# A decoder kernel: context turned before the tokens, wider column sums, and ten turns of the unit matrix ahead of five waits

### What is the reference?

```python
# x: (4, 256, 256)   ctx_2048: (4, 256, 256)
# 1. gated recurrence
q = silu(x @ Wq1 @ Wq2); f = sigmoid(x @ Wk1 @ Wk2); v = x @ Wv
h = scan(a=f, b=(1 - f) * v)                     # along the 256 tokens
out = q * h
out = out * rsqrt(mean(out * out) + EPS) * norm_w
x = x + out @ Wo
# 2. four experts chosen by token id, whose three weights are all ctx_2048
g = silu(x @ ctx[e].T); u = x @ ctx[e].T; y = (g * u) @ ctx[e].T
# 3. ternary linear; 4. causal attention with 16 heads, then @ w_out.T
# 5. fp8-rounded attention, 8 groups x 2 heads of 128, to itself and to the context
cat = concatenate([core, xout]); catq = fp8(cat / proj_smooth)
x = x + (catq @ wproj.T) * (proj_in_scale * proj_w_scale)
# 6. router, 128 experts as mixtures of 8 basis experts (w_gate, w_up, w_down), one shared expert
```

### Which lines change?

- The context is loaded as four DMAs of its own semaphores, ahead of the first weights; it is turned before the tokens of the first half, and ScalarE takes it in that order.
- The load of the token ids moves behind x's second half.
- The sums of squares are products with 128 columns of ones in place of one; VectorE copies one column in 128.
- Ten turns of the unit matrix are put ahead of five waits: before the two "Q" turns of tokens, the second attention output product, the values of item 4 and the first output item. They write into the bank of the product that follows.
- The loads of `w_up` and `w_down` move one slot later, with a semaphore of their own.

```diff
+SPARE_TURNS = 10
...
+    take(*[("ctx", n) for n in range(NE)])
     take(("xT", "R", 0, 0), ("xT", "R", 0, 1))
-    take(*[("ctx", n) for n in range(NE)])
...
                 sp.dma_start(x[0], c.x_in[0]).then_inc(x_loaded[0], 16)
-                sp.dma_start(c.tok_rows[:], c.tok_in).then_inc(token_loaded, 16)
+                for n in range(NE):
+                    sp.dma_start(raw[:, n], a["ctx_2048"][n].rearrange("(r p) i -> p r i", p=P)).then_inc(ctx_loaded[n], 16)
                 sp.dma_start(c.w_q1, whole("L0_attn_Wq1")).then_inc(w1_loaded, 16)
                 sp.dma_start(c.w_k1, whole("L0_attn_Wk1")).then_inc(w1_loaded, 16)
-                sp.dma_start(raw[:, 0:4], a["ctx_2048"].rearrange("e (r p) i -> p e r i", p=P)).then_inc(ctx_loaded, 16)
...
                 sp.dma_start(x[1], c.x_in[1]).then_inc(x_loaded[1], 16)
+                sp.dma_start(c.tok_rows[:], c.tok_in).then_inc(token_loaded, 16)
...
                         for tile, src in late:
                             sp.dma_start(tile, src).then_inc(late_loaded, 16)
+                    if o.n == LATE_SLOT + 1:
+                        for tile, src in late_up:
+                            sp.dma_start(tile, src).then_inc(up_loaded, 16)
...
+                def keep_busy(bank, count):
+
+                    for i in range(count):
+                        pe.transpose(c.ps[:, bank, i % 4 * P:(i % 4 + 1) * P], c.ident[:], c.ident[:])
+
                 def turn_tokens(stage, h, tokens, count):
+                    if stage == "Q":
+                        keep_busy(fills.claim(pe, ("xT", stage, h, 0)), SPARE_TURNS)
                     pe.wait_ge(normed[h], count)
...
                 def context():
-                    pe.wait_ge(ctx_loaded, 16)
                     for n in range(NE):
+                        pe.wait_ge(ctx_loaded[n], 16)
                         turn_square(("ctx", n), raw[:, n])
...
                 def recur_in(h):
-                    turn_tokens("R", h, xn[h], normed_count("R"))
                     if h == 0:
                         context()
+                    turn_tokens("R", h, xn[h], normed_count("R"))
...
-                            last = pe.matmul(c.ps[:, bank, t:t + 1], square[h][f][:, t * P:(t + 1) * P], c.ones[:, 0:1],
+                            last = pe.matmul(c.ps[:, bank, t * P:(t + 1) * P], square[h][f][:, t * P:(t + 1) * P], c.ones[:],
                                              start=f == 0, stop=f == NF - 1)
...
                 def heads_out(h):
+                    if h == 1:
+                        keep_busy(fills.claim(pe, ("Yc", h, 0)), SPARE_TURNS)
                     pe.wait_ge(heads_ready, 4 * h + 4)
...
                         bank = fills.bank(name) if t else fills.claim(pe, name)
+                        if t == 0 and o.n == 4:
+                            keep_busy(bank, SPARE_TURNS)
                         last = product(bank, t * W_WIDTH, 3, t)
...
                 def output_item(o):
+                    if o.n == 4:
+                        keep_busy(fills.claim(pe, ("slot", o.n, ADD)), SPARE_TURNS)
                     pe.wait_ge(cat_ready, o.n - 3)
...
                 def mix_basis(h, t):
+                    if h == 0 and t == 0:
+                        pe.wait_ge(up_loaded, 16 * len(late_up))
...
-                take_tokens("R", 0)
                 for n in range(NE):
                     take_square(("ctx", n), c.ctxT[:, n])
+                take_tokens("R", 0)
...
-                    fills.drain(v.tensor_copy(c.sums[:, h, :], c.ps[:, bank, 0:HT]), ("sum", h))
+                    fills.drain(v.tensor_copy(c.sums[:, h, :], c.ps[:, bank, :].rearrange("p (t n) -> p t n", n=P)[:, :, 0]), ("sum", h))
...
-        c.ones = sb("ones", P, 2)
+        c.ones = sb("ones", P, P)
```

More of the change, by code:

```diff
@@ L426, in front_stage @@
         w1_loaded, w2_loaded, wo_loaded = st.sem("w1_loaded"), st.sem("w2_loaded"), st.sem("wo_loaded")
-        ctx_loaded, tern_loaded = st.sem("ctx_loaded"), st.sem("tern_loaded")
+        ctx_loaded, tern_loaded = [st.sem(f"ctx_loaded{n}") for n in range(NE)], st.sem("tern_loaded")
         proj_loaded, out_loaded = st.sem("proj_loaded"), st.sem("out_loaded")
@@ L444, in front_stage @@
         raw_loaded, hi_ready = st.sem("raw_loaded"), st.sem("hi_ready")
-        late_loaded, shared_loaded = st.sem("late_loaded"), st.sem("shared_loaded")
+        late_loaded, up_loaded, shared_loaded = st.sem("late_loaded"), st.sem("up_loaded"), st.sem("shared_loaded")
         raw_p_loaded, raw_kv_loaded = st.sem("raw_p_loaded"), st.sem("raw_kv_loaded")
@@ L485, in front_stage @@
         late = [(c.w_router, a["L1_ffn_w_router"].rearrange("(k p) n -> p k n", p=P)),
-                (c.w_gate, a["L1_ffn_w_gate"].rearrange("(k p) n -> p k n", p=P)),
-                (c.w_up, a["L1_ffn_w_up"].rearrange("(k p) n -> p k n", p=P)),
-                (c.w_down, a["L1_ffn_w_down"])]
+                (c.w_gate, a["L1_ffn_w_gate"].rearrange("(k p) n -> p k n", p=P))]
+        late_up = [(c.w_up, a["L1_ffn_w_up"].rearrange("(k p) n -> p k n", p=P)), (c.w_down, a["L1_ffn_w_down"])]
         late_shared = [(c.w_sgate, a["L1_ffn_shared_w_gate"].rearrange("(k p) n -> p k n", p=P)),
@@ L627, in _ @@
                 sp.wait_ge(late_loaded, 16 * len(late))
+                sp.wait_ge(up_loaded, 16 * len(late_up))
                 sp.wait_ge(shared_loaded, 16 * len(late_shared))
```

### Where does the old version spend its time?

The page is one execution under the profiler, slowest core; times in us unless marked ns, Lnnn a source line. Parts: engine busy times, 40 slices in busy tenths (PEclk is TensorE's granted clock), DMA queues, the critical chain, the costliest instruction groups (busy, mean ns, idle before and its releaser), DMA issues.

```text
span 924.3 us, 14815 instructions
## 1 busy us (share of the span) xinstructions
PE 857.9 (93%) x4742; PEld 637.8 (69%) x4742; DVE 702.9 (76%) x1573; ACT 563.3 (61%) x2045; POOL 133.7 (14%) x183
## 2 busy tenths in 40 slices
PE   5999999999887788999999999999999999899997
PEld 3656566656656666888787887878788787655554
DVE  3683553565777888888889898888988888897853
ACT  3542324575563966877778786877778687652311
POOL 3001020200001212212212121121212121100000
PEclk9999999899979998999999999999999999999999
DMA  7001000000100133242343343333332225420000
GB/s 235 1 0 57 1 0 1 1 2 1 54 6 23 58 79 81 70 106 67 78 109 100 72 123 72 86 86 81 89 87 75 69 69 165 109 71 21 1 23 23
DMA packets 63949, 56.72 MB, mean 61 GB/s; under 512 B 11073, under 2 KB 62850, under 8 KB 63874
## 3 DMA queue, kind: packets, MB, share of 16 engines
q1 hardware_dynamic: 63776, 55.76, 22.9%
q10 hardware_dynamic: 98, 0.03, 0.0%
HBM read 21.15 MB, written 1.05 MB: 24 GB/s over the span
## 4 chain that ended last, share of the span: by engine, by line
PE 66%; DVE 14%; ACT 7%; SPq 5%; issue 4%; DMA 2%; POOL 1%; DVEq 0%
PE ps L948 11%; PE ps L961 9%; PE ps L890 6%; SPq L589 5%; PE ps L976 4%; PE ps L1034 4%; PE ps L915 4%; PE ps L935 3%; PE ps L744 3%; PE ps L734 2%; PE ps L757 2%; ACT group_squares L1301 2%; PE ps L853 2%; PE ps L796 2%; PE ps L722 2%
## 5 line engine op out<-in xcount | busy, mean ns | idle before, releaser
L1359 ACT ACTIVATE group_probs<-ps,score_bias 128x256 f32<-128x256 f32 x256 | 117.4, 485 | 51.0 <-DVE score_bias L1789 51.0
L1789 DVE TENSOR_REDUCE score_bias<-ps 128x2 f32<-128x512 f32 x128 | 87.0, 690 | 40.9 <-PE ps L961 40.7
L961 PE MATMUL ps<-group_kT,group_qT 128*128 128x256 f32 x512 | 115.8, 379 | 0.6 <-ACT group_qT L1325 0.6
L961 PEld LDWEIGHTS ps<-group_kT,group_qT 128*128 128x128 f32 x512 | 97.1, 190 | 26.9 <-issue 8.4
L1301 ACT ACTIVATE group_squares<-ps 128x128 f32<-128x128 f32 x384 | 105.7, 347 | 9.4 <-PE ps L890 9.0
L1301 ACT ACTIVATION_READ_ACCUMULATOR group_squares<-ps 128x1 f32 x384 | 97.9, 280 | 0.0
L1347 ACT ACTIVATE group_cat_y<-ps,vec_inv 128x256 bf16<-128x256 f32 x128 | 53.9, 474 | 60.1 <-PE ps L948 57.1
L2133 POOL TENSOR_TENSOR head_rstd<-head_sum,minus_half 128x7 f32<-128x7 f32 (+1 forms) x64 | 86.8, 1356 | 5.3
L890 PE MATMUL ps<-group_w_hi,front_xq 128*128 128x256 f32 x256 | 74.1, 317 | 0.0
L2132 POOL TENSOR_SCALAR head_sum<-head_sum 128x7 f32<-128x7 f32 (+1 forms) x64 | 13.8, 215 | 415.3 <-ACT group_values_x L1316 415.2
L1800 DVE TENSOR_SCALAR group_probs<-group_probs,score_inv 128x256 f32<-128x256 f32 x256 | 72.7, 347 | 0.2
(11 more groups left out here) (294 smaller groups left out, 1947.2 us busy)
## 6 DMA issues: line engine op xcount, KB each, us to landing
second<-laid SPq DMA_DIRECT2D x256, 64.0 KB, 2.0
group_probsT<-front_quant SPq DMA_DIRECT2D x240, 64.0 KB, 2.0
group_raw_p<-in_L_xattn_wproj_dram SPq DMA_DIRECT2D x16, 256.0 KB, 3.3
group_raw_w<-in_L_xattn_wq_dram SPq DMA_DIRECT2D x8, 256.0 KB, 2.9
group_raw_w<-in_L_xattn_wqx_dram SPq DMA_DIRECT2D x8, 256.0 KB, 3.1
group_raw_w<-in_L_xattn_w_kv_x_dram SPq DMA_DIRECT2D x16, 128.0 KB, 3.2
x_all<-in_x_dram SPq DMA_DIRECT2D x2, 512.0 KB, 6.2
front_work<-in_ctx_dram SPq DMA_DIRECT2D x1, 1024.0 KB, 6.7
```

The costliest lines, as they stand in the source:

```text
L961: last = pe.matmul(c.ps[:, bank, t * S:(t + 1) * S], c.qT[:, side, h, t * P:(t + 1) * P], c.kT[:, side, :], start=True, stop=True)
L1359: last = act.activation(c.probs[:, side, h, t, :], c.ps[:, fills.bank(name), t * S:(t + 1) * S], ACT.Exp, bias=c.score_bias[:, i:i + 1], a ...
L1789: v.tensor_reduce(c.score_bias[:, i:i + 2], c.ps[:, bank, :].rearrange("p (t n) -> p t n", n=S), AX.X, ALU.max, negate=True).then_inc(nega ...
```

### How long did it take before?

| | us |
|---|---|
| time before, median of 3 runs | 930.89 |
| lowest and highest of them | 924.49, 932.22 |
| the profiled execution's own time | 927.09 |
| its span in the profile | 924.3 |
| TensorE (PE) busy | 857.9 (93%) |
| VectorE (DVE) busy | 702.9 (76%) |
| ScalarE (ACT) busy | 563.3 (61%) |
| share of TensorE in the chain that ended last | 66% |
| share of VectorE in it | 14% |
| mean granted clock of TensorE | 0.982 |

### What was predicted before the run?

TensorE was taken to bound the first 60 us, mostly VectorE and the probabilities' queue around 290 to 353 us. 2.5 + 1.7 + 1.9 - 0.5 = 5.6 us, from 930.89 to about 925 us, range 917 to 932 us.

### Faster or slower?

Run time went down by 1.3%.

The changed kernel takes 916.10 us (median of 5 executions, 912.96 to 918.09), the kernel before 927.07 us (median of 5, 922.98 to 932.22). The ratio is 0.9874, with a 95% interval of 0.9837 to 0.9910: 11.7 us faster, between 8.3 and 15.1 us (the medians alone differ by 11.0 us). With the three executions known ahead of the prediction the median before was 930.89 us; it was high by nearly 4 us.

The account below looks back on a forecast made before the run.

Parts of the forecast that it names:

- The step that failed: At 40 to 53 us, sums of 128 columns keep TensorE filled, so the output product behind them gains 1.7 us.
- The context ahead of the tokens: Before the first product, the context's sixteen turns (2.82 us) move into the wait for the first layernorm: 2.5 us gained.
- The turns ahead of the first output item: At 353 us, turns just ahead of the item's wait keep the clock up: 1.9 us gained.
- The five packets: Ten turns ahead of five waits cost at most 1.8 us each, mostly hidden in waits: 0.5 us added in all.
- The starting point: Time of the whole kernel before, from which the gain was subtracted: 930.89 us, with runs spread over 8 us.
- The other side: At the five packets, turns hold up work while the clock falls anyway; only the context's 2.5 us stays: 937 us.
- The later loads of `w_up` and `w_down`: The split of the late loads was counted as nothing.

Follow-up runs that it names:

- the first experiments: Changed kernel without first-Q turns, without any packet, or with one-column sums; kernel before with first-Q turns alone. The kernel before, timed alongside: median 927.77 us of 17 executions.

### Why the direction was right and the size too small

**The main cause.** The gain is 11.7 us, and the largest part that the timings show is the widening of the recurrence's sums of squares from one column of ones to 128. Put alone into the kernel before, it gave a ratio of 0.9955 (0.9923 to 0.9987), 4.2 us. Taken alone out of the changed kernel, it left a ratio of 0.9956 instead of 0.9874, 0.8% or 7.6 us, with some 3 to 12 us by the two intervals; the medians, 921.13 and 916.10 us, differ by 5.0 us. It is the only part that was timed alone with a gain clear of noise. What it does is shown by the clock: with one-column sums the clock fell in the output product behind them in four traces of five, with wide sums in none of four.

**The step that failed.** The prediction said of the sums that they should keep TensorE filled and that this "gives 1.7 us". The direction was right and the size of this term was off: the timings give 4.2 and 7.6 us. (1.7 us lies inside the interval of the first, 1.2 to 7.1 us, and outside that of the second.) The term was read from one execution, in which the first of the two output products took 8.72 us and the second, undisturbed, 7.01 us; the second was taken as the yardstick. But both follow one-column sums, and each can be hit. In one of the five traces with one-column sums both were, with sums and products together at 26.03 us against 20.97 us with wide sums; in three only the first was, for 1.7 us; in one neither was. In all four traces with wide sums both products took 6.91 or 6.92 us.

How far this carries shows in the stretch from the first product to the attention's query product, which holds both recurrences. It took 126.74 to 126.79 us in the four traces with wide sums and in the one-column trace with no drop, 128.20 to 128.43 us with one drop and 131.66 us with two. The mean loss of the five one-column traces is 1.9 us, the largest 4.9 us. So the traces show how the term can be larger than 1.7 us, but not the 4 to 8 us that the timings give as a middle; where the rest is lost stays open. The executions of the kernel before fall in two kinds: 18 of 46 had a mean granted clock below 0.98 and took about 930 us, the others about 924 us, and none of the slow kind was traced. With the wide sums alone there was none of that kind in 12, with the early context alone 4 in 12. But with the ten turns ahead of the first "Q" turns alone there was none in 10 either, and none in 12 with everything but the wide sums. So the mean clock (0.981 to 0.985 when the wide sums were put in, 0.992 to 0.987 when they were taken out, each time 0.5% of 925 us, 4.6 us of full-speed time) fits the sums, but doesn't single them out.

**The context ahead of the tokens** was put at 2.5 us. Over all traces the first product started at 11.34 to 12.29 us where the context came first and at 14.37 to 14.97 us where it did not, 2.9 us apart in the mean. Timed alone it was 0.9983 (0.9950 to 1.0017), 1.6 us, which the spread of the executions doesn't tell from nothing. The step holds in the traces.

**The turns ahead of the first output item** were put at 1.9 us. The way from this product to the next one's start went from 18.27 to 16.38 us. The product took 2.18 or 2.19 us in every trace with the turns and 3.55 us or more in every one without. From its start to the end of the span it was 567.9 or 568.0 us with the turns and 569.5 to 570.9 us without. The step holds, and is rather 2.4 than 1.9 us.

**The five packets** were charged with 0.5 us. They cost nothing that shows: ten turns last 1.31 us, and each of the five waits shrank and was still there. With all five left out the kernel took 916.81 us, ratio 0.9899 (0.9862 to 0.9937), so all together are worth about 2 us by the middle of the ratios, whose intervals overlap; the output item alone accounts for that.

**A gain that was not forecast and that no part of the change is shown to bring.** Between 142 and 291 us the trace after was 4.3 us shorter. It looked like the work of the turns ahead of the first "Q" turns. But this stretch took 142.8 to 144.2 us in all eight other traces, with these turns or without, with the early context alone, with the wide sums alone: only the trace of before had 148.4 us. In it the clock fell three times in the stretch, once at 259 us on TensorE's part of the chain, where in the others it fell 4 to 15 us later. One trace of before can't say how often that happens, nor whether a part of the change makes it rarer; the turns alone gave 0.9973 (0.9943 to 1.0003), which leaves room for up to 5 us.

**The starting point** was the median of three executions, 930.89 us; with five it is 927.07 us. The prediction warned that the three spread over 8 us, but subtracted from 930.89 us all the same. From 927.07 us its 5.6 us would have led to 921.5 us. The two errors add up: of the 9 us between the forecast 925 us and the measured 916.10 us, 3.8 us are the start and the rest is the gain.

**The other side,** turns that hold up the work and a time of 937 us, did not come. Every packet lies in a wait.

**What stays open.** The later loads of `w_up` and `w_down` were not tried alone, but they act behind the first output item, and from there to the end the trace with the later loads and no turns took 570.3 us, against 569.5 to 570.9 us in the four traces with the loads as before: they show no gain. The wide sums alone (4.2 us) and the early context alone (1.6 us) come to 5.8 us, and the changed kernel without turns is 9.4 us ahead of the kernel before. So the missing 3.6 us are already in that kernel and don't come from the turns. Whether the two parts together give more than each alone, or whether it is noise, isn't shown; the three intervals, 3 us or more wide on either side, cover it.

### What carries over to other kernels?

In this kernel products of one column counted as fully busy in the profile, and yet the clock fell at or behind them in four traces of five. Giving them 128 columns cost 0.1 us (3.57 against 3.46 us for 32 passes), and the work behind them ran at full speed in four traces of four. Clock drops fall differently in each execution of one and the same program, so a loss seen once is a sample: look at every place of the same kind, and compare times and mean granted clocks over many executions before a term is sized. A stretch that gets shorter between two traces belongs to the change only when taking that part out brings it back.

### What did the runs show of the hardware?

- The time of one unchanged kernel follows its granted clock. Four of the 17 executions of the kernel before that were timed for the first experiments:

| mean granted clock | us |
|---|---|
| 0.986 | 922.17 |
| 0.982 | 922.63 |
| 0.978 | 927.77 |
| 0.973 | 931.69 |

  All 17 lie within 3 us of a straight line. From 0.986 to 0.973, 0.013 of a span of 925 us are 12 us of lost full-speed time, and 9.5 us of them show in the time.
- One-column products, back to back for 3.46 us, count as fully busy in the profile (13.00 of 13.00 us at 40 to 53 us) and yet the clock falls at or behind them in some executions: in the five traces with them, once at both recurrences, three times at the first, once at neither. With 128 columns it fell at neither in four traces of four. The Trainium skill, "TensorE: Matmul & The Clock Gate", Part 1, says that the gate follows how busy the array has been of late and that its window runs free of the kernel's start, so that the same kernel meets it at another phase each time. The traces fit this, in that drops of the same kernel come at different places; the window itself they don't show.
- Once fallen, the clock stayed at 0.50 for 3 to 10 us, even with TensorE busy throughout (260 to 268 us in the trace of before).
- Ten turns of a 128 by 128 matrix take 1.31 us at the full clock. Ahead of the first output item, where TensorE waits 2.0 us, the product behind took 2.18 or 2.19 us with them in four traces of four, and 3.55 us or more in five traces of five without.
